# Two graph layers in one block of programs, with overlaid buffers and part of the input split moved to TensorE

### What does this kernel compute?

```python
def layer_0(x, adj, H_v):
    scores = squeeze(x @ H_v, -1)
    logits = where(adj != 0, adj * scores[None, :], finfo.min)
    e = where(adj != 0, exp(logits - max(logits, axis=1)), 0.0)
    weights = e / sum(e, axis=1)
    return weights @ x

def layer_1(x, adj, W):
    A_hat = adj + eye(8192)
    d = sum(A_hat, axis=1) ** (-0.5)
    return relu((d[:, None] * A_hat * d[None, :]) @ (x @ W.T))

x = layernorm(x + layer_0(x, adj, H_v))
x = layernorm(x + layer_1(x, adj, W))
```

### Which lines change?

Both layers are built first, as functions for each engine, and one block of programs then calls the first layer's and the second layer's function of each engine in turn. The buffers of the second layer lie over those of the first: `edges` over logits slot 1, the first four quads of `support` over slot 2, the rest of it over `x_parts` and slot 0, the split edges over `scores`, and the small ones (`y_in`, `x1`, `wT`, `sums`, `y1`) over the f16 pieces. PSUM is shared too: the second layer accumulates in `absent`. Waits on the first layer's semaphores guard the reuse. SyncE issues the second layer's first four edge loads at step 7 of period 62 and its first three loads of rows at step 7 of period 63; VectorE runs the second layer's first preparation (`prepare`) within period 64.

At the start, quarters 2 and 3 of x's low parts are no longer computed on VectorE. TensorE forms gain * x - high in PSUM with two products per tile (an f32 one with a diagonal of the gain, an f16 one with minus the identity), in eight rounds of four tiles, and ScalarE copies each round out as f16. Block 0's first edge sum moves ahead of the square root of the bound on ScalarE. The diff, without indentation changes:

```diff
 def graph_network(nc, x, adj, h_v, w_turned, adj_turned, out):
-attention_layer(nc, x, adj, h_v, scores_row, y_rows, ident)
-convolution_layer(nc, adj_turned, w_turned, y_rows, out, ident)
+second = convolution_layer(nc, ctx, store, banks, done, adj_turned, w_turned, y_rows, out)
+first = attention_layer(nc, ctx, store, banks, done, second, x, adj, h_v, scores_row, y_rows)
+block = ctx.enter_context(nc.Block())
+@block.sync
+def _(sp):
+    first.sync(sp)
+    second.sync(sp)
...
+@block.vector
+def _(dve):
+    first.vector(dve)
+    second.vector(dve)
...
+X_PARTS = [(-3, 5), (-3, 7), (-2, 3), (-2, 5)]
+BY_DVE = 2
+REST = (QUARTERS - BY_DVE) * QUARTER // BLOCKS
+REST_AT = {(-2, 6): range(0, REST // 2), (-1, 0): range(REST // 2, REST)}
...
 def sync(sp):
...
+    if t == 62 and k == 7:
+        second.load_edges(sp)
+    if t == 63 and k == 7:
+        second.load_rows(sp)
     if k == 7 and does(t, -1):
-        store(r, off - 1)
+        put_row(r, off - 1)
-for i in range(SLOTS):
-    sp.wait_ge(y_free[i], 16 * (1 + len(range(i, NB, SLOTS))))
...
 def gpsimd(pool):
...
-    pool.wait_ge(x_low, 2 * o + k // PAIRS + 1)
+    q = 2 * o + k // PAIRS
+    if q < BY_DVE:
+        pool.wait_ge(x_low, q + 1)
+    else:
+        pool.wait_ge(x_rest, REST // 2 * (q - BY_DVE + 1))
...
 def scalar(act):
     for q in range(QUARTERS):
...
         act.activation(x_parts[:, rows, 0, :], x_all[:, rows, :], ACT.Square,
                        accum_out=squares[:, q:q + 1]).then_inc(squared, 1)
+    sum_adj(0, 0, 0)
     act.wait_ge(bound_ready, 1)
     act.activation(small[:, 2:3], small[:, 1:2], ACT.Sqrt).then_inc(rooted, 1)
...
+    def x_low_rest(i):
+        act.wait_ge(rest_summed, i + 1)
+        j = BY_DVE * QUARTER + i * BLOCKS
+        act.activation(x_parts[:, j:j + BLOCKS, 1, :],
+                       (turned, acc_pair)[i % 2][:, :].rearrange("p (t d) -> p t d", d=D),
+                       ACT.Copy).then_inc(x_rest, 1)
...
         o, there, kk = ahead(off, t, k, SUM_AHEAD)
-        if there and kk % 2 == 0:
+        if there and kk % 2 == 0 and (t, k) != (-3, 7):
             sum_adj(r, o, kk)
+        for i in REST_AT.get((t, k), ()):
+            x_low_rest(i)
         o, there, kk = ahead(off, t, k, EXP_AHEAD)
         if there and kk % 2 == 0:
             exponentiate(r, o, kk)
...
 def vector(dve):
...
+    dve.tensor_scalar(minus, ident[:, :], -1.0, None, ALU.mult)
+    dve.tensor_scalar(gain_diag, ident[:, :], gains[:, 0:1], None, ALU.mult
+                      ).then_inc(diag_ready, 1)
...
-    if (t, k) in X_PARTS:
+    if (t, k) in X_PARTS[:BY_DVE]:
         x_low_part(X_PARTS.index((t, k)))
...
+    if t == 64 and k == 2:
+        second.prepare(dve)
...
 def tensor(pe):
...
+    pe.wait_ge(diag_ready, 1)
+    for i in range(REST):
+        q, part = divmod(i, REST // 2)
+        if part == 0:
+            pe.wait_ge(x_high, BY_DVE + q + 1)
+        if i >= 2:
+            pe.wait_ge(x_rest, i - 1)
+        for a in range(BLOCKS):
+            j = BY_DVE * QUARTER + i * BLOCKS + a
+            to = (turned, acc_pair)[i % 2][:, a * D:(a + 1) * D]
+            pe.matmul(to, gain_diag, x_all[:, j, :], start=True, stop=False,
+                      skip_group_check=True)
+            mm = pe.matmul(to, minus, x_parts[:, j, 0, :], start=False, stop=True,
+                           skip_group_check=True)
+        mm.then_inc(rest_summed, 1)
...
     if t == 0:
-        pe.wait_ge(x_low, QUARTERS)
+        pe.wait_ge(x_low, BY_DVE)
+        pe.wait_ge(x_rest, REST)
...
+def load_first_edges(sp):
+    sp.wait_ge(done.masked, NB * STEPS // 2)
+    for c in range(PLACES):
+        load_edges(sp, adj_turned, edges, edges_in, 0, c)
+
+def load_first_rows(sp):
+    for u in range(DMA_PLACES):
+        sp.wait_ge(done.dma_turned[u], 32 * len(range(u, NB * DMA_PIECES, DMA_PLACES)))
+    load_y(sp, 0)
+    sp.wait_ge(done.multiplied, NB * STEPS - 2)
+    load_y(sp, 1)
+    load_y(sp, 2)
+
 def sync(sp):
+    sp.wait_ge(support_lo, 1)
+    load_y(sp, Y_BUFS)
+    sp.wait_ge(done.multiplied, NB * STEPS)
+    sp.dma_start(wT[:, :, :], w_turned.rearrange("(k p) d -> p k d", p=P)).then_inc(w_in, 16)
...
 def high_support(q):
     act.wait_ge(normal_in, q + 1)
+    if q == NEAR_QUADS:
+        act.wait_ge(done.multiplied, NB * STEPS)
     act.activation(support[:, BLOCKS * q:BLOCKS * (q + 1), 0, :],
                    y_in[:, q % Y_BUFS, :, 0:D], ACT.Copy).then_inc(support_hi, 1)
...
+def prepare(dve):
+    dve.memset(eps[:, :], EPS)
+    vector_periods(dve)(0, -1, -1)
```

More of the change, by code:

```diff
@@ L1 @@
+from collections import namedtuple
 from contextlib import ExitStack
@@ L53, in does @@
     return t is None or 0 <= t + lag < NB
+Store = namedtuple("Store", "ident logits x_all x_parts scores high dma_hi dma_lo pe_hi pe_lo "
+                            "support edges edges_hi edges_lo y_in x1 sums y1 wT")
+Banks = namedtuple("Banks", "turned acc acc_pair absent sums rows")
+Done = namedtuple("Done", "masked multiplied dma_turned y_free")
+Attention = namedtuple("Attention", "sync gpsimd scalar vector tensor")
+Convolution = namedtuple("Convolution", "load_edges load_rows sync gpsimd scalar prepare vector tensor")
@@ new lines, with buffers, sb, over @@
+DMA_PIECES = 3
+DMA_PLACES = 2
+PE_PLACES = 3
+Y_BUFS = 3
+def buffers(nc, ctx):
+    ident = ctx.enter_context(nc.sbuf_tensor("ident", [P, P], F32))
+    halves = DMA_PIECES + 2 * DMA_PLACES + 2 * PE_PLACES
+    with ExitStack() as layer:
+        def sb(name, shape, dt):
+            return layer.enter_context(nc.sbuf_tensor(name, shape, dt))
+        logits12 = sb("logits12", [P, 2, N], F32)
+        x_parts = sb("x_parts", [P, NB, 2, D], F16)
+        logits0 = sb("logits0", [P, N], F32)
+        scores = sb("scores", [P, N], F32)
+        high = sb("high", [P, DMA_PIECES, GROUP], F16)
+        dma_hi = sb("dma_hi", [P, DMA_PLACES, GROUP], F16)
+        dma_lo = sb("dma_lo", [P, DMA_PLACES, GROUP], F16)
+        pe_hi = sb("pe_hi", [P, PE_PLACES, GROUP], F16)
+        pe_lo = sb("pe_lo", [P, PE_PLACES, GROUP], F16)
+    def over(name, shape, dt):
+        return ctx.enter_context(nc.sbuf_tensor(name, shape, dt))
+    edges = over("edges", [P, PLACES, LOAD], F32)
+    support = over("support", [P, NB, 2, D], F32R)
+    edges_hi = over("edges_hi", [P, RING, GROUP], F32R)
+    edges_lo = over("edges_lo", [P, RING, GROUP], F32R)
+    rest = over("rest", [P, halves * GROUP // 2], F32)
+    ys = Y_BUFS * BLOCKS * ROW
+    return Store(
+        ident=ident,
+        logits=[logits0[:, :], logits12[:, 0, :], logits12[:, 1, :]],
+        x_all=logits12[:, :, :].rearrange("p a (t d) -> p (a t) d", d=D),
+        x_parts=x_parts, scores=scores,
+        high=high, dma_hi=dma_hi, dma_lo=dma_lo, pe_hi=pe_hi, pe_lo=pe_lo,
+        support=support, edges=edges, edges_hi=edges_hi, edges_lo=edges_lo,
+        y_in=rest[:, 0:ys].rearrange("p (u a d) -> p u a d", a=BLOCKS, d=ROW),
+        sums=rest[:, 0:2 * WIDE].rearrange("p (h i) -> p h i", h=2),
+        y1=rest[:, 2 * WIDE:2 * WIDE + BLOCKS * D].rearrange("p (a d) -> p a d", d=D),
+        x1=rest[:, ys:ys + BLOCKS * ROW].rearrange("p (a d) -> p a d", d=ROW),
+        wT=rest[:, ys + BLOCKS * ROW:ys + BLOCKS * ROW + 2 * D].rearrange("p (h d) -> p h d", h=2))
@@ new lines, in attention_layer @@
+    gains = sb("gains", [P, 2], F32)
+    gain_diag = dma_hi[:, 0, 0:2 * P].bitcast(F32)
+    minus = pe_hi[:, 0, 0:P]
+    scores_turned, top_turned, spread = acc[1], absent[:, 0:P], absent[:, P:P + 2]
+    h_in = sem("h_in")
+    x_in = [sem(f"x_in{i}") for i in range(QUARTERS)]
+    ident_zero = sem("ident_zero")
+    ident_ready = sem("ident_ready")
+    scored = sem("scored")
+    scores_turn = sem("scores_turn")
+    score_rows_ready = sem("score_rows_ready")
+    scores_out = sem("scores_out")
@@ new lines, in attention_layer @@
+    scores_in = [sem(f"scores_in{i}") for i in range(LOADS)]
+    squared = sem("squared")
+    topped = sem("topped")
+    top_turn = sem("top_turn")
+    bound_ready = sem("bound_ready")
+    rooted = sem("rooted_bound")
+    chain = sem("prepare_chain")
+    gain_pair = sem("gain_pair")
+    gain_spread = sem("gain_spread")
+    gains_ready = sem("gains_ready")
+    x_high = sem("x_high")
+    x_low = sem("x_low")
+    diag_ready = sem("diag_ready")
+    rest_summed = sem("rest_summed")
+    x_rest = sem("x_rest")
@@ new lines, in attention_layer @@
+    loaded = [sem(f"loaded{i}") for i in range(SLOTS * LOADS)]
+    x_loaded = [sem(f"x_loaded{i}") for i in range(SLOTS)]
+    marked = sem("marked")
+    adj_summed = sem("adj_summed")
+    scaled = sem("scaled")
+    max_found = sem("max_found")
+    bias_ready = sem("bias_ready")
+    exp_done = sem("exp_done")
+    high_ready = sem("high_ready")
+    low_ready = sem("low_ready")
+    carried = sem("carried")
+    pe_turned = sem("pe_turned")
+    hi_ready = sem("hi_ready")
+    lo_ready = sem("lo_ready")
@@ new lines, in periods, with static_below, dma_piece, pe_piece @@
```

(222 more changed lines are left out.)

1252 lines of the change are left out of this document (493 added, 759 removed).

### Where does the old version spend its time?

One profiled execution on the slowest core, in us unless ns is written; L12 is line 12 of the kernel. 1 busy time (PEld: TensorE's weight loads), 2 busy tenths in 40 slices (PEclk: granted clock), 3 DMA queues, 4 the chain that ended last, 5 costly groups with the idle time before them and its releaser, 6 DMA issues. The chain is left out here.

```text
span 3291.8 us, 58821 instructions
## 1 busy us (share of the span) xinstructions
PE 3107.8 (94%) x21252; PEld 2687.2 (82%) x21252; DVE 2454.5 (75%) x3391; ACT 2147.7 (65%) x2225; POOL 1638.6 (50%) x758
## 2 busy tenths in 40 slices
PE   0799999999999999999999799999999999999998
PEld 0688888888888888888889688888888888888887
DVE  7999999999999999999996865544455544555444
ACT  5898989898989898988896544444343444444443
POOL 4898989898989898989894000000000000000000
PEclk9999999999999999999999899999999999999999
DMA  6898889897889888888894865555655555555553
GB/s 231 223 232 217 238 218 238 221 236 210 241 219 233 220 231 222 225 224 236 222 238 106 289 222 194 196 193 197 205 202 195 201 195 200 196 193 196 193 197 122
DMA packets 532636, 696.95 MB, mean 212 GB/s; under 512 B 416688, under 2 KB 466288, under 8 KB 466288
## 3 DMA queue, kind: packets, MB, share of 16 engines
q1 hardware_dynamic: 532336, 692.97, 71.8%
HBM read 575.28 MB, written 16.94 MB: 180 GB/s over the span
## 5 line engine op out<-in xcount | busy, mean ns | idle before, releaser
L332 POOL TENSOR_TENSOR logits<-logits,scores 128x2048 f32<-128x2048 f32 x256 | 1178.0, 4603 | 157.8 <-ACT logits L368 157.8
L879 DVE TENSOR_TENSOR edges_lo<-edges,edges_hi 128x1024 fp32r<-128x1024 f32 x512 | 627.6, 1226 | 689.2 <-ACT edges_hi L802 688.7
L802 ACT ACTIVATE edges_hi<-edges 128x1024 fp32r<-128x1024 f32 x512 | 542.8, 1061 | 844.9 <-PE a_acc L985 821.1
L594 PE MATMUL acc<-x_parts,pe_hi 128*128 128x256 f16 x5120 | 865.0, 275 | 19.0 <-issue 19.0
L979 PE MATMUL a_acc<-edges_hi,support 128*128 128x512 f32 x2048 | 800.7, 391 | 19.5 <-DVE support L871 19.5
L982 PE MATMUL a_acc<-edges_lo,support 128*128 128x512 f32 x2048 | 797.4, 389 | 0.0
L985 PE MATMUL a_acc<-edges_hi,support 128*128 128x512 f32 x2048 | 797.3, 389 | 0.0
L594 PE MATMUL acc<-x_parts,pe_lo 128*128 128x256 f16 x2560 | 703.4, 275 | 0.0
L771 POOL MEMSET passed<- 128x1 f16 x240 | 24.8, 103 | 1289.4 <-DMA edges<-in_adj_turned 1289.4
L464 DVE TENSOR_SCALAR absent<-logits 128x2048 f32<-128x2048 f32 x256 | 586.4, 2291 | 45.1 <-issue 44.4
L472 DVE CUSTOM_DVE_ANT_0 logits<-logits,absent 128x2048 f32<-128x2048 f32 x256 | 584.5, 2283 | 0.2
(11 more groups left out here) (80 smaller groups left out, 2378.2 us busy)
## 6 DMA issues: line engine op xcount, KB each, us to landing
logits<-in_adj SPq DMA_DIRECT2D x256, 1024.0 KB, 5.5
edges<-in_adj_turned SPq DMA_DIRECT2D x256, 1024.0 KB, 4.8
y_rows<-y SPq DMA_DIRECT2D x64, 130.0 KB, 2.7
y_in<-y_rows SPq DMA_DIRECT2D x16, 520.0 KB, 3.8
x_again<-y_rows SPq DMA_DIRECT2D x16, 520.0 KB, 5.8
logits<-in_x SPq DMA_DIRECT2D x4, 2048.0 KB, 16.8
y<-in_x SPq DMA_DIRECT2D x64, 128.0 KB, 2.3
out<-y SPq DMA_DIRECT2D x16, 512.0 KB, 3.0
```

Source lines behind the costliest of these rows:

```text
L332: pool.tensor_tensor(chunk(o + 1, k, 2), chunk(o, k, 2), scores[:, k * GROUP:(k + 2) * GROUP], ALU.mult).then_inc(scaled, 1)
L594: mm = pe.matmul(acc[off % 2][:, 0:D], weights[:, tile], x_parts[:, j, part, :], start=(j == 0 and weights is hi and part == 0), stop=(j = ...
L802: act.activation(high[:, k % RING, :], edges[:, c % PLACES, k % 2 * GROUP:(k % 2 + 1) * GROUP], ACT.Copy).then_inc(hi_ready, 1)
L879: dve.tensor_tensor(low[:, k % RING, :], edges[:, k // 2 % PLACES, k % 2 * GROUP:(k % 2 + 1) * GROUP], high[:, k % RING, :].bitcast(F32), ...
```

### How fast was the old version?

| | before |
|---|---|
| median of three runs | 3297.41 us (3288.11 to 3300.95) |
| profiled execution, own time | 3293.6 us |
| its span | 3291.8 us |
| TensorE matmul busy | 3107.8 us, 94% |
| VectorE busy | 2454.5 us, 75% |
| ScalarE busy | 2147.7 us, 65% |
| GpSimd busy | 1638.6 us, 50% |

### What was expected?

TensorE or VectorE is busy almost without a break inside both layers, so gains come only where TensorE stands still: 3297.4 - 18.5 (boundary) - 9 (first exponential) - 1 (edge sum) = 3269 us, range 3256 to 3283.

### Did it help?

Change in run time: -0.87%.

| | before | after |
|---|---|---|
| median | 3296.07 us (4 runs, 3288.11 to 3300.95) | 3264.94 us (4 runs, 3262.97 to 3266.76) |
| ratio, 95% interval | | 0.9913 (0.9901 to 0.9925) |
| span of the profiled execution | 3291.8 us | 3261.5 us |
| last product of the first layer ends | 1811.07 us | 1801.11 us |
| first product of the second layer starts | 1830.61 us | 1800.86 us |

The kernel is 31 us faster. A second measurement of the changed kernel, beside the kernel before, gave 3264.8 against 3294.47 us, a ratio of 0.9907 (0.9892 to 0.9922).

The account below looks back on a forecast made before the run.

Parts of the forecast that it names:

- The gap closes: Boundary between the layers: TensorE's idle 19.5 us nearly vanish, the second layer's first product following block 63 nearly at once.
- The boundary's size: Boundary: 18.5 us of the 19.5 gained, as the second quad's rows load late and VectorE paces the first group.
- The first exponential: Start of the first layer: it moves from 87.1 to about 78 us rather than 72, 9 us gained.
- The edge sum moved ahead: Start of the first layer: moving this sum ahead is worth under 1 us.
- That the gains of the start reach the end in full: Start and boundary both precede a stage without slack, so gains of 18.5, 9 and 1 us add.

Follow-up runs that it names:

- the old start: Changed kernel with all four quarters of x's low parts on VectorE again, no sums of x on TensorE, first edge sum in its old place: 3271.48 us, then 3272.29 us.

### Why was the prediction right, and where one of its steps was not?

The main cause of the 31 us is the boundary between the layers. TensorE stood still there for 19.5 us before the change and goes over without a pause after it. With only this part of the change in the kernel it took 3272.3 us against 3294.5 us before, so 22 us of the gain are the boundary's; the new start brought the rest, 3264.8 us in the same comparison, 7.5 us. The prediction had 3269 us, from 18.5 us at the boundary and 10 us at the start. That is a gain of 28.5 us forecast against 29.7 us in this comparison, and it is so close by luck as well: the boundary brought about 3.5 us more than forecast and the start about 2.5 us less.

**The gap closes: right.** The forecast was that the second layer's edges would be loaded under the last two blocks, that ScalarE would begin its chain at its last eviction, and that the first product would follow block 63, the first layer's last, nearly at once. It does: the last product of the first layer starts at 1800.84 us, the first of the second at 1800.86. Taking the parts of it away one after the other shows what closes the gap. With VectorE's preparation put behind block 63 a gap of 6.83 us opens; with the loads put behind it as well it is 18.19 us, out of 19.54 us with two separate blocks of programs. So, taken away in this order, preparation under the last block is worth 6.8 us, early loads 11.4 us, and the single block of programs by itself only 1.35 us. That single block matters because it lets an engine begin the second layer while another still ends the first.

**The boundary's size: a little low.** One microsecond was taken off for VectorE's pace in the second quad. TensorE did wait 0.89 us there. But the gap had also cost clock, which the prediction had no term for: in the kernel before the granted clock was half, 1.2 instead of 2.4 GHz, from 1814 to 1834 us, and the first eight products of the second layer came 0.43 us apart instead of 0.23; now they come 0.23 apart from the start. The second effect outweighs the first a little: from its first to its last product the second layer is 0.6 us shorter than before. The traces give about 20 us for the boundary, the medians 22 us, with an interval of 18 to 27 us.

The half pace behind an idle stretch agrees with the Trainium skill's page "TensorE: Matmul & The Clock Gate", section "What's actually happening", which has a cold clock of 1.2 GHz and a warm one of 2.4 GHz; here it showed as 0.43 us against 0.23 us for the same product.

**The first exponential: right in size, by the path given, with two terms that made up for each other.** The forecast was that removing two low parts of 6.4 and 8.7 us from VectorE would not bring 15 us, because the rounds of sums on TensorE and their copies on ScalarE stand ahead of the exponential, so that it would move from 87.1 to 78 us. It moved to 77.4 us. The rounds took 21.5 us (51.6 to 73.1), forecast 22 us from 53 us on. That rested on 0.7 us for an f32 product and an f16 one, taken from transposes on an idle TensorE. The pairs ran at other paces: 1.07 us in the first round and half of that, 0.54 us, in the later ones, with waits for ScalarE's copies between. Only the average over the 32 pairs, waits included, is 0.67 us. The forecast also ended the rounds at 75 us and put the exponential at 78 without naming what fills the 3 us. The trace names it. ScalarE copies the last round out (1.0 us), takes an edge sum (1.9 us) and loads a table (1.28 us), while the maximum is known at 72.8 us. Before the change the edge sum and the load were over when ScalarE began its wait of 10.2 us for the maximum. The page "ScalarE: Activation LUTs" of the Trainium skill, section "What ACT_TABLE_LOAD costs", gives 1283 ns for such a load, and this trace agrees with 1.28 us.

**The edge sum moved ahead: priced too low, without a reason.** It was priced at under 1 us. Putting it back alone moved the first exponential by 1.6 us, from 77.37 to 78.97; the kernel's time did not show it (3265.0 us in a single run). The sum did not bring the first mask earlier (55.56 us with it in its old place, 55.85 us in the new). It left the stretch between ScalarE's high parts, so that the third high part, and with it the rounds on TensorE, came 1.6 us sooner.

**That the gains of the start reach the end in full: the step that failed.** The prediction added them because both stretches, it held, precede a stage without slack. The first product of the first layer starts 12.2 us earlier, even more than the 10 us of the forecast. But 7.5 us remain at the end. The first layer, from its first product to its last, takes 1710 us on average with the old start (three traces, 1708.1 to 1712.5) and 1714 us with the new one (five traces, 1711.5 to 1716.5). About 2 us of the difference go in the first block, where TensorE waits longer for VectorE's low parts (3.8 us against 2.3 before the change). Behind such a wait the granted clock fell to half for a stretch in four of the five traces with the new start and in one of three with the old, which costs 1.6 us each time. The other 2.6 us go at the nine turns of the layer's loop, where a block takes 30.2 to 33.3 us instead of 25.97. The turns cost 50.0 us on average with the new start and 47.4 us with the old, but single traces overlap (46.9 to 51.8 and 45.9 to 49.1 us), so this second share is not firm. The blocks behind the first, turns taken out, take the same time in all eight traces (1632.6 to 1633.1 us).

At the turns TensorE waits for nothing that the profile shows, 32 to 34 us in nine waits with the new start and 19 to 20 us with the old, while VectorE waits 26 to 30 us instead of 44 to 46. Why the waits are split so differently is open: the kernel with the old start also has fewer instructions on TensorE ahead of the loop, and no run separated this from the time at which the engines arrive. The page "Runtime: NRT & Kernel Launch" of the Trainium skill, section "Instruction fetch mechanics", says that a taken branch to code not held on the engine forces a fetch before execution goes on; the waits at the turns would fit that, but no run here shows the fetch itself.

### What carries over to other kernels?

When two stages of a kernel meet, look at the time from the last product of one to the first product of the next, and list what fills it: loads, the preparation chain, the barrier. Here the barrier was 1.35 us of 19.5 us, and what filled the rest were loads and a preparation chain, which could go under the last block once the second stage's buffers lay over those that come free first. When work is moved off a busy engine at the start, follow the engine that receives it: of 14 us gained on VectorE, ScalarE's order passed on 10 us to the first exponential, and 7.5 us reached the end, so measure the end and not only the first event.

### What did the runs show of the hardware?

- While TensorE stood still at the boundary, the granted clock fell to half, and it came back once the products of the second layer were running. In the kernel before (the number ahead of the last two in a row is the granted clock):

```profile
1814.00:1834.00 20.00, 3.39 (x8) 2.71 (x9) 7.62 (x17) 6.14 (x8) 2.04 (x7) 0.50 0.90 329
1835.00:1850.00 15.00, 15.00 (x68) 12.40 (x67) 14.79 (x27) 8.75 (x11) 0.20 (x2) 1.00 0.78 267
```

- A turn of the loop in the first layer costs 4.3 to 7.3 us beyond a block's 25.97 us, and its size varies from turn to turn in one kernel. Behind the wait products in f16 with 256 columns take 0.63 us for two instead of 0.38. The nine turns differ by up to 5 us in sum between traces of kernels with the same first layer (46.9 to 51.8 us), and that is nearly all by which the layer's time differs between them (1711.5 to 1716.5 us).
- VectorE's low part of x (128 x 4096 elements, two inputs) and GpSimd's product (128 x 2048) take turns where they meet, each running whole. Out of each other's way they take 4.4 and 4.5 us. In the kernel before, a product ran until 59.9 us; VectorE's low part, begun at 57.84, took 6.39 us and ended at 64.2, 4.3 us behind the product; and the next product, begun at 59.88, took 8.72 us and ended at 68.6, 4.4 us behind the low part. The last low part took 8.66 us in the same way. So of the 15.1 us that the two low parts held VectorE, about 6 us were waits for GpSimd. With these two gone only the first product, which met an earlier low part, was long, and the others took 4.5 us. First the kernel before, then the changed one:

```profile
59.88 8.72 POOL L332 TENSOR_TENSOR logits<-logits,scores 128x2048 f32<-128x2048 f32 x1
```

```profile
47.02 8.65 POOL L423 TENSOR_TENSOR logits<-logits,scores 128x2048 f32<-128x2048 f32 x1 [45.54 <-DVE x_parts L559]
...
60.15 4.52 POOL L423 TENSOR_TENSOR logits<-logits,scores 128x2048 f32<-128x2048 f32 x1
```

The page "SBUF — State Buffer" of the Trainium skill, section "SBUF: two separate sides", has the two engines take a shared pair of ports in turn, each for a whole instruction, when VectorE has two inputs in SBUF and GpSimd reads SBUF; the times above agree with it.
